# Four groups of token tiles instead of three in the first routing stage, with the last group's choice beside the first expert tiles

### What is the reference?

```python
def _L0_ffn_ref(x, Wr, br, W1, b1, W2, b2):          # 8 experts, the best 2 of each token
    scores = jnp.einsum('bsd,de->bse', x, Wr) + br
    _, topk_idx = jax.lax.top_k(scores, 2)
    indicator = jax.nn.one_hot(topk_idx, E).sum(-2)
    weights = jax.nn.softmax(jnp.where(indicator > 0, scores, neg_inf), axis=-1)
    for i in range(E):
        xi = x * indicator[..., i:i + 1]
        h = relu(einsum(xi, W1[i]) + b1[i])
        out = out + (einsum(h, W2[i]) + b2[i]) * weights[..., i:i + 1]
x = x + 0.5 * _L0_ffn_ref(_layernorm(x), ...)         # first stage; x is 4 x 1024 x 128, float32
x = x + _L0_attn_ref(_layernorm(x), ...)              # 16 heads of 8
x = x + 0.5 * _L0_ffn_ref(_layernorm(x), ...)         # second expert stage
```

### Which lines change?

The first stage has four groups, of 4, 8, 8 and 12 token tiles. The first two share one plan and cover expert tiles 0 to 4; the third covers 5 to 12, the fourth 13 to 38, as before. The third group's plan is made before expert tile 0. The last group's scores are still computed before expert tile 0, but its pick, count and place, its plan and its assignment run beside expert tiles 0 to 5. The first four token tiles are normalised by themselves, and the tiles that VectorE normalises are 0, 1 and 4 to 7. PE runs ten matmuls on the identity after the second group has been scattered, ahead of the expert tiles. The second stage keeps its order.

```diff
-SIZES = ((12, 8, 12), (16, 8, 8))
-GROUPS = len(SIZES[0])
+SIZES = ((4, 8, 8, 12), (16, 8, 8))
+GROUPS = max(len(sizes) for sizes in SIZES)
+PIECES = 3
...
+        self.pieces = g + 1 - (len(SIZES[f]) - PIECES)
+        self.plan = PIECES * f + self.pieces
...
-YOURS = 8
+DVE_NORM = (0, 1, 4, 5, 6, 7)
+ACT_NORM = tuple(t for t in range(TILES) if t not in DVE_NORM)
...
-    later = turns[0:2] + routers[0:2] + pick(1) + turns[2:4] + routers[2:3] + turns[4:5] + routers[3:5]
-    later += [("count", 1, 0), ("place", 1, None), ("plan", 0, None), ("assign", 0, None), *pick(2), ("count", 2, 0), ("place", 2, None)]
-    blocks = [routing(0), later]
+    A, B, C, last = FIRST
+    blocks = [turn(A.quads) + router(A.quads) + turn(B.quads) + pick(A.ph), router(B.quads), places(A) + pick(B.ph), places(B),
+              plan(B), turn(C.quads) + router(C.quads) + pick(C.ph) + places(C) + turn(last.quads[:2]) + router(last.quads[:1])
+              + turn(last.quads[2:]) + router(last.quads[1:]) + plan(C)]
...
-    beside = [[[("plan", 1, None), ("assign", 1, None)], [], [("plan", 2, None)], [("assign", 2, None)], [], [], [],
-               [("gates", 0, None), ("gates", 1, None)], [("gates", 2, None)]],
+    picks = pick(last.ph)
+    beside = [[picks[:1], picks[1:] + places(last)[:1], places(last)[1:], [], plan(last)[:1], plan(last)[1:], [],
+               [("gates", 0, None), ("gates", 1, None)], [("gates", 2, None), ("gates", 3, None)]],
...
-            first = FIRST[0].tiles
-            look(0, first)
-            scales(0, first)
-            for t in range(YOURS):
-                dve.tensor_scalar(XN[:, t, 0:D], X[:, t, :], mv[:, t, 0:1], rout[:, t:t + 1],
-                                  ALU.subtract, ALU.mult).then_inc(xn_ready, 1)
-            look(first, TILES)
+            one, two = FIRST[0].tiles, FIRST[0].tiles + FIRST[1].tiles
+            first_pick, second_scores, second_pick, second_place, first_plan, others = ROUTES.blocks[:6]
+            look(0, one)
+            scales(0, one)
+            apply(t for t in DVE_NORM if t < one)
+            look(one, two)
+            scales(one, two)
+            apply(t for t in DVE_NORM if t >= one)
             dve.wait_ge(consts, 4)
             dve.wait_ge(r_loaded, 16 * 2)
-            aside(ROUTES, ROUTES.blocks[0], link)
-            scales(first, TILES)
+            aside(ROUTES, first_pick, link)
+            look(two, 16)
+            aside(ROUTES, second_scores, link)
+            aside(ROUTES, second_pick, link)
+            look(16, 22)
+            aside(ROUTES, second_place, link)
+            look(22, TILES)
+            scales(two, TILES)
+            aside(ROUTES, first_plan, link)
             constants()
-            aside(ROUTES, ROUTES.blocks[1], link)
-            dve.wait_ge(xn_act, TILES - YOURS)
+            aside(ROUTES, others, link)
+            dve.wait_ge(xn_act, len(ACT_NORM))
...
             pe.wait_ge(w_copied, 1)
+            pe.wait_ge(scattered[1], FIRST[1].scattered)
+            for _ in range(10):
+                pe.matmul(bank[6][:, 0:P], ident[:, :], ident[:, :], start=True, stop=True)
             experts(0)
```

More of the change, by code:

```diff
@@ L27 @@
 NST = FULL + E - 1
-ENDS = tuple(tuple(2 * sum(sizes[:g + 1]) * P // ST - (E - 1) for g in range(GROUPS - 1)) + (NST,) for sizes in SIZES)
+ENDS = tuple(tuple(max(0, 2 * sum(sizes[:g + 1]) * P // ST - (E - 1)) for g in range(len(sizes) - 1)) + (NST,)
+             for sizes in SIZES)
 LEVELS = ((8, 16), (16, 24))
@@ L38 @@
 PAD = 16
-SEGS = GROUPS * E
+SEGS = PIECES * E
 W2_AT = HID
@@ L57, in __init__ @@
     def __init__(self, f, g):
-        self.f, self.g, self.ph = f, g, GROUPS * f + g
+        self.f, self.g, self.ph = f, g, len(SIZES[0]) * f + g
         self.tiles = SIZES[f][g]
         self.start = sum(SIZES[f][:g])
-        self.final = g == GROUPS - 1
+        self.final = g == len(SIZES[f]) - 1
+        self.pieces = g + 1 - (len(SIZES[f]) - PIECES)
+        self.plan = PIECES * f + self.pieces
         self.first = ENDS[f][g - 1] if g else 0
@@ L71, in __init__ @@
         self.scattered = 16 * 2 * sum(SIZES[i][g] for i in range(f + 1))
-PHASES = [Group(f, g) for f in range(2) for g in range(GROUPS)]
-FIRST = PHASES[:GROUPS]
-SECOND = PHASES[GROUPS:]
+        self.at = self.start if f == 0 and g < 2 else 0
+STAGE = [[Group(f, g) for g in range(len(SIZES[f]))] for f in range(2)]
+FIRST, SECOND = STAGE
+PHASES = FIRST + SECOND
 def whole(f, t):
@@ L84, in whole @@
     if t < near:
-        return ENDS[f][1] + E
+        return ENDS[f][-2] + E
     if t < far:
-        return 2 * far * P // ST + E - 1 + max(0, FIRST[1].start + FIRST[1].tiles - far if f == 0 else 0)
+        return 2 * far * P // ST + E - 1 + max(0, STAGE[f][-1].start - far)
     return NST
@@ L168, in project @@
     return items + rsqrt_of(b * BT, (b + 1) * BT)
-GATES = {(1, 12): 5}
+GATES = {(0, 3): FIRST[3].ph, (1, 12): SECOND[2].ph}
 SOON = 4
@@ L340, in routes, with turn @@
 def routes():
-    q = FIRST[1].quads[0]
-    turns = [("r_turn", n, 0) for n in range(q, q + 5)]
-    routers = [("router", n, 0) for n in range(q, q + 5)]
-    later = turns[0:2] + routers[0:2] + pick(1) + turns[2:4] + routers[2:3] + turns[4:5] + routers[3:5]
-    later += [("count", 1, 0), ("place", 1, None), ("plan", 0, None), ("assign", 0, None), *pick(2), ("count", 2, 0), ("place", 2, None)]
-    blocks = [routing(0), later]
-    r = SECOND[2].quads[0]
-    beside = [[[("plan", 1, None), ("assign", 1, None)], [], [("plan", 2, None)], [("assign", 2, None)], [], [], [],
-               [("gates", 0, None), ("gates", 1, None)], [("gates", 2, None)]],
[L352 to L355, removed]
+    def turn(quads):
+        return [("r_turn", n, 0) for n in quads]
@@ new lines, in router, with places, plan @@
+    def router(quads):
+        return [("router", n, 0) for n in quads]
+    def places(G):
+        return [("count", G.ph, 0), ("place", G.ph, None)]
+    def plan(G):
+        return [("plan", G.ph, None), ("assign", G.ph, None)]
+    A, B, C, last = FIRST
+    blocks = [turn(A.quads) + router(A.quads) + turn(B.quads) + pick(A.ph), router(B.quads), places(A) + pick(B.ph), places(B),
+              plan(B), turn(C.quads) + router(C.quads) + pick(C.ph) + places(C) + turn(last.quads[:2]) + router(last.quads[:1])
+              + turn(last.quads[2:]) + router(last.quads[1:]) + plan(C)]
@@ new lines, in routes @@
+    ahead = len(blocks)
+    r = SECOND[2].quads[0]
+    picks = pick(last.ph)
+    beside = [[picks[:1], picks[1:] + places(last)[:1], places(last)[1:], [], plan(last)[:1], plan(last)[1:], [],
+               [("gates", 0, None), ("gates", 1, None)], [("gates", 2, None), ("gates", 3, None)]],
+              [[("r_turn", r, 0)] + norm(7, "rnorm"), [("plan", SECOND[1].ph, None), ("router", r, 0)],
+               [("r_turn", r + 1, 0), ("assign", SECOND[1].ph, None)], [("router", r + 1, 0)], pick(SECOND[2].ph),
+               places(SECOND[2]), plan(SECOND[2])[:1], [], plan(SECOND[2])[1:], [],
+               [("gates", SECOND[0].ph, None), ("gates", SECOND[1].ph, None)], [], [], [], [("gates", SECOND[2].ph, None)]]]
@@ L359, in routes @@
         beside[1][29 + t // 3 if t < 16 else 35 + (t - 16) // 2].append(("close", t, None))
-    return blocks + beside[0] + beside[1], beside
+    return blocks + beside[0] + beside[1], beside, ahead
 PREFIX = Plan(first_batch(), lambda i, kind, n: 7)
@@ L365 @@
 GENERAL = Plan(general_plan(), lambda i, kind, n: 6 + i % 2, PREFIX)
-_blocks, BESIDE = routes()
-STARTING = sum(step is not None for block in _blocks[:2] for _, _, step in block)
+_blocks, BESIDE, _ahead = routes()
+STARTING = sum(step is not None for block in _blocks[:_ahead] for _, _, step in block)
 TURNS = [("r_turn", n) for n in range(TILES // 4)]
@@ L467, in build @@
         known = sb("known", [P, 2 + GROUPS, E])
-        bound_i = sb("bound_i", [P, GROUPS, E], I32)
-        bound = sb("bound", [P, GROUPS + 1, E])
+        bound_i = sb("bound_i", [P, PIECES, E], I32)
+        bound = sb("bound", [P, PIECES + 1, E])
         left = sb("left", [P, SEGS])
@@ L671, in load @@
                     N = f * NST + n
-                    for G in PHASES[f * GROUPS:(f + 1) * GROUPS]:
+                    for G in STAGE[f]:
                         if n == G.first:
-                            sp.wait_ge(planned, G.ph + 1)
+                            if G.pieces:
+                                sp.wait_ge(planned, G.plan)
                             sp.wait_ge(scattered[G.g], G.scattered)
@@ L697, in blank_ends @@
                 def blank_ends():
-                    sp.wait_ge(planned, f * GROUPS + GROUPS)
+                    sp.wait_ge(planned, STAGE[f][-1].plan)
                     for e in range(E):
@@ L706, in experts @@
                 for n in range(NST):
-                    if n + XSLOTS == PHASES[f * GROUPS + GROUPS - 1].first:
+                    if n + XSLOTS == STAGE[f][-1].first:
                         blank_ends()
@@ L752, in _ @@
```

(84 more changed lines are left out.)

### Where does the old version spend its time?

One profiled execution on the slowest core, in us unless ns is written; L12 is line 12 of the kernel. 1 busy time (PEld: TensorE's weight loads), 2 busy tenths in 40 slices (PEclk: granted clock), 3 DMA queues, 4 the chain that ended last, 5 costly groups with the idle time before them and its releaser, 6 DMA issues.

```text
span 932.8 us, 16514 instructions
## 1 busy us (share of the span) xinstructions
PE 797.6 (86%) x5445; PEld 422.7 (45%) x5445; DVE 460.4 (49%) x1739; ACT 748.7 (80%) x1019; POOL 339.2 (36%) x405
## 2 busy tenths in 40 slices
PE   3629999988688988889889888999889879999992
PEld 3527888866521222222222222222212268888881
DVE  7576322465557385323655545434443457422463
ACT  1417888845489989999999999999999947888881
POOL 3677777535601120000210002100570424775552
PEclk9999999999889999999999999999999979999996
DMA  8423433312101000000000000005111012432424
GB/s 248 116 81 87 129 90 84 114 36 68 31 19 46 2 1 1 2 1 1 2 1 2 1 1 2 1 5 177 39 53 26 30 41 59 128 92 81 149 81 136
DMA packets 65098, 52.78 MB, mean 57 GB/s; under 512 B 7846, under 2 KB 58839, under 8 KB 65008
## 3 DMA queue, kind: packets, MB, share of 16 engines
q1 hardware_dynamic: 55920, 34.73, 13.5%
q0 software_dynamic: 9088, 16.94, 5.6%
HBM read 29.56 MB, written 23.90 MB: 57 GB/s over the span
## 4 chain that ended last, share of the span: by engine, by line
PE 52%; ACT 21%; DVE 13%; issue 10%; POOL 1%; DMA 1%; ACTq 0%; SPq 0%; POOLq 0%; DVEq 0%
ACT arena L1357 21%; PE psum L1429 13%; PE psum L1442 12%; PE psum L1532 10%; PE psum L1518 4%; PE psum L1461 3%; PE psum L1494 2%; PE psum L1408 2%; PE psum L1417 2%; PE psum L1472 1%; PE psum L1489 1%; DVE oT L1051 1%; DVE X L1004 1%; POOL chosen_y L777 1%; PE psum L1467 1%
## 5 line engine op out<-in xcount | busy, mean ns | idle before, releaser
L1357 ACT ACTIVATE arena<-psum 128x1024 f32<-128x1024 f32 x512 | 474.4, 1126 | 23.9 <-PE psum L1518 23.6
L1532 PE MATMUL psum<-arena,V 128*16 128x512 f32 x2048 | 270.5, 600 | 14.4 <-DVE oT L1051 13.8
L769 POOL DMA_INDIRECT sorted_x<-XN,dest x128 | 124.4, 972 | 147.0 <-DVE dest L932 109.2
L1330 ACT ACTIVATE arena<-psum,arena 128x256 f32<-128x256 f32 x312 | 138.4, 474 | 32.2 <-PE psum L1429 32.0
L1429 PE MATMUL psum<-arena 128*128 128x256 f32 x624 | 153.1, 390 | 1.6 <-ACT arena L1322 0.9
L1442 PE MATMUL psum<-arena 128*128 128x256 f32 x624 | 150.4, 384 | 0.0
L1518 PE MATMUL psum<-weights 32*128 32x512 f16 x1024 | 101.9, 388 | 43.9 <-ACT arena L1357 38.9
L777 POOL DMA_INDIRECT chosen_y<-own,y_at x108 | 105.8, 980 | 81.2 <-DVE own L1028 56.0
L1429 PEld LDWEIGHTS psum<-arena 128*128 128x128 f32 x624 | 115.7, 196 | 16.5 <-DVE arena L1021 2.3
L1442 PEld LDWEIGHTS psum<-arena 128*128 128x128 f32 x624 | 115.0, 194 | 13.9
L786 POOL TENSOR_TENSOR sq<-qk 128x256 f32<-128x256 f32 x32 | 19.8, 618 | 221.1 <-DVE V L1105 221.1
(11 more groups left out here) (174 smaller groups left out, 761.8 us busy)
## 6 DMA issues: line engine op xcount, KB each, us to landing
xs<-sorted_x SPq DMA_DIRECT2D x78, 130.0 KB, 2.2
weights<-chosen_y SPq DMA_DIRECT2D x5, 1024.0 KB, 5.3
weights<-in_L_ffn_W_dram SPq DMA_DIRECT2D x2, 2048.0 KB, 8.9
weights<-in_L_ffn_W_dram SPq DMA_DIRECT2D x16, 256.0 KB, 6.4
sorted_x<-zeros SPq DMA_DIRECT2D x23, 130.0 KB, 5.4
X<-in_L_attn_x_dram SPq DMA_DIRECT2D x8, 256.0 KB, 4.3
sorted_x<-XN,dest POOLq DMA_INDIRECT x128, 2.3
weights<-chosen_y SPq DMA_DIRECT2D x1, 2048.0 KB, 8.4
```

Of the source, the lines that this page charges most:

```text
L769: pool.indirect_dma_start(xs_dram, bass.IndirectOffsetOnAxis(ap=dest[:, k, i:i + 1], axis=0), XN[:, i, :], None).then_inc(scattered[G.g], 16)
L1330: act.activation(hid[:, N % 2, c, :], bank[c][:, 0:ST], ACT.Relu, bias=wbuf[:, N % 2, B1_AT + c:B1_AT + c + 1]).then_inc(relu_done, 1)
L1357: act.activation(probs[:, u % PSLOTS, :], psum[:, at:at + 2, :].rearrange("p b n -> p (b n)"), ACT.Exp, scale=UNSCALE).then_inc(exp_done, 1)
L1532: mm = pe.matmul(bank[6][32 * j:32 * j + VW, :], V[:, b % 2, c, 4 * g + j, :], probs[:, u % PSLOTS, j % 2 * 512:(j % 2 + 1) * 512], start= ...
```

### How fast was the old version?

| what | value |
|---|---|
| time, median of 3 executions | 937.86 us (937.3 to 938.72) |
| the profiled execution's own time | 934.6 us |
| its span | 932.8 us, mean granted clock 0.977 |
| busy, share of the span | PE 86%, ACT 80%, DVE 49%, POOL 36% |
| first expert tile's first matmul starts | 66.96 us |
| line 1429, PE, all 624 instructions | 153.1 us busy, mean 390 ns |
| line 769, POOL scatter, 128 issues | 124.4 us busy |

### What was expected?

PE bounds the first expert stage from 90 us; ahead of it VectorE's routing chain decides tile 0's start. The terms sum to -1.5 - 1.9 + 2.5 = -0.9 us, so 936.9 us, range 932.5 to 940.8.

### Faster or slower?

Change in run time: +0.89%.

| | before | changed |
|---|---|---|
| time, median | 937.58 us (934.52 to 938.72) | 946.11 us (944.62 to 947.58) |
| the profiled execution's own time | 934.6 us | 947.58 us |
| its span | 932.8 us | 945.7 us |
| first expert tile's first matmul | 66.96 us | 68.63 us |

The changed kernel is slower: the ratio to the kernel before is 1.0089 (95% interval 1.0064 to 1.0113). Each median here is that of four executions; the ratio is an estimate of its own, so the quotient of two medians can differ from it a little. The forecast was 936.9 us, in a range from 932.5 to 940.8.

The account below looks back on a forecast made before the run.

Parts of the forecast that it names:

- start of tile 0: First expert stage: VectorE's pieces laid end to end put tile 0 at about 65.5 us, 1.5 us gained.
- warm-up (tile 0 itself): PE, tile 0's first layer: 3.75 us against tile 1's 1.75; a warm PE gives back up to 2.0, counted as 1.9.
- count beside tile 1: PE's count waits behind the second half of VectorE's pick (1.73 us); with copy and count PE loses about 2.5 us.
- tiles 3 to 38: Later expert tiles: no term in the sum; plan and assignment beside tiles 4 and 5 cost the same 1.7 us.
- The first scatter: Head of the first stage: should start some 4 us before its 27.63 us, but does not bind the start.
- VectorE's waits for scores: Head, before tile 0: much of the work put in fills time in which VectorE waited for router scores; no size given.
- 63 us for the end of the plan: VectorE's head: the third group's plan ends at about 63 us, with the pieces laid end to end.
- likelier case: Tile 0's first layer: the ten matmuls gain 1.9 us, though they may end several microseconds too early.
- The plan and assignment: Beside tiles 4 and 5: cost the same 1.7 us that they cost before tile 5 at 90.11 us.

### Why was the prediction wrong?

The largest part of the 8.5 us by which the kernel got slower: the last group's `count` on PE was put beside expert tile 1, in the same slot as the second half of the pick that it reads. VectorE starts that half only after it has copied the rows of tile 0 that PE transposes back in this slot, so PE stood idle for 2.13 us between the two layers of tile 1, and the matmuls behind the wait ran slowly. From tile 1 to tile 2 the changed kernel needed 7.92 us, the kernel before 3.91. Moving the count alone one tile later, where its pick is long done, brought 946.11 us down to 941.75 and that distance to 3.96 us.

The forecast's sum against the profile, in us, each term as the difference from the kernel before:

| term | forecast | measured | missed by |
|---|---|---|---|
| start of tile 0 | -1.5 | +1.7 | 3.2 |
| warm-up (tile 0 itself) | -1.9 | +0.4 | 2.3 |
| count beside tile 1 | +2.5 | +4.5 | 2.0 |
| tiles 3 to 38 | 0 | +2.1 | 2.1 |
| sum | -0.9 | +8.7 | 9.6 |

So the count is the largest cost, and the start of tile 0 the largest miss.

- **The wait of the count was foreseen, but mis-sized.** The forecast took 2.5 us for copy, half pick and count. That is near what they cost where the matmuls behind them kept their speed: with the third group's plan put earlier, and the count left beside tile 1, tiles 1 to 3 took 2.9 us more than in the kernel before. Left out was the granted clock, which fell behind the pause in the changed kernel. Its windows, 68 to 75 and 75 to 83 us (busy us by engine, granted clock, DMA share, GB/s), show 0.61 and 0.83, between the two levels of 1.2 and 2.4 GHz. The first of them holds tile 0's slow first layer; in the second the low part lies behind the pause, since a window from 79 to 83 us alone shows 0.66. The second layer took 2.77 us instead of 1.73, the next first layer 2.19 instead of 1.73. Measured: 4.0 us up to the start of tile 2 and 0.5 more up to tile 3.

```profile
68.00:75.00 7.00, 6.37 (x20) 5.21 (x21) 1.73 (x7) 3.70 (x7) 5.20 (x6) 0.61 0.22 68
75.00:83.00 8.00, 5.87 (x25) 4.78 (x24) 3.00 (x13) 3.52 (x7) 0.97 (x1) 0.83 0.19 52
```

- **The earlier start had the wrong sign, and this is the step that failed.** Forecast was tile 0 at about 65.5 us, measured 68.63. The pieces of VectorE's work were laid end to end with their durations from the rows of before, where the first scales (the normalisation factors of the first group's token tiles) are taken over twelve tiles and come at 7.74 us. With four tiles they come at 4.98 us, beside POOL's fill of V, a buffer of the attention stage (4.20 to 8.29 us), and stand until it ends: 3.31 us for two instructions of 0.17 each. The small first group thus gained nothing at its very start, while its extra round of scales, pick and place had to be paid. With the fill moved away tile 0 started at 65.78 us, close to the 65.5 of the forecast. So a duration was carried to a place where another engine held the instruction up. The kernel before had a small sign of it: there the same operation took 0.59 us at 7.74 us, beside the last part of the fill, and 0.21 us over more token tiles after it. The first scatter tells the same: forecast some 4 us earlier, it came 2.53 us earlier (25.10 us) and with the fill moved 5.40 (22.23 us). The Trainium skill has this in "SBUF — State Buffer", section "SBUF: two separate sides": VectorE's two-port modes and GpSimd share a pair of ports that one instruction holds whole, and the other blocks. By that page, which says in its section "Who interferes with whom" that tensor-scalar operations can enter such a mode, the trace agrees: the two blocked ones ended 0.03 us after their fills. The ports themselves stand in no trace.

- **That VectorE's waits for scores would be filled was only partly so.** The forecast said that much of the added work fills them. Up to tile 0 they came to 10.5 us in the kernel before and to 5.2 us in the changed one; of these it stood idle 0.62, 2.19 and 1.51 us for the last group's scores, with the third group's plan, which needs none of them, behind. With the plan put ahead of the scores tile 0 started at 64.44 us, 4.19 earlier, though POOL's fill still stood in the way, and the kernel took 940.67 us. How much of these waits the forecast's 63 us for the end of the plan held is not on record.

- **The warm-up was judged rightly in kind, wrongly in the likelier case.** Forecast were 1.9 us, with the doubt that the matmuls might end too early. They ended at 63.4 us, and PE idled 3.43 us before the transpose at 67.03; tile 0's first layer took 3.75 us with them and 3.72 without them. Where other edits brought tile 0 to within 1.8 us of their end, it took 1.89 to 1.97. The late start is not the only reason: with the fill moved the matmuls came earlier too, PE idled 3.60 us behind them, and the first layer took 3.75 us.

- **The plan and assignment cost what was forecast**, 1.7 us before tile 7 (from +4.92 to +6.66) instead of before tile 5. The forecast took this as neutral, and it was.

- **The rest was not foreseen.** From tile 7 to tile 31 the lag grows from 6.66 to 7.40 us in steps of at most 0.24, and from there to tile 33 by 1.27 us, where the first layer of tile 32 took 3.62 us against 3.28: a stretch at the lower clock behind a wait of 3.4 us for VectorE, which both kernels have. How long the slow part lasts differed from run to run (3.62, 2.39 and 1.89 us in kernels of the same work), and what sets it stays open.

The sum as measured at the last expert tile of the stage: 1.7 (start) + 0.4 (slow clock in tile 0) + 4.0 (count) + 0.5 (slow clock in tile 2) + 0.7 + 1.3 = 8.6, against 8.70 on the timeline. The 0.4 is no firm cost of the change: from tile 0 to tile 1 the changed kernel took 6.13 us, and 5.63 with the count moved, an edit that touches nothing before tile 1. Four groups are no loss in themselves: with the count moved and the plan ahead of the scores the kernel took 935.25 us, beside 937.74 for the kernel before.

### What carries over to other kernels?

A small step that a busy engine takes on the side belongs a slot behind the step of the other engine that feeds it. In the same slot the busy engine waits for the whole of that step, in the middle of dense work, and its own work may run slowly afterwards. Within an in-order engine, put the work that needs nothing ahead of the copies that wait for another engine: that order alone moved the start by 4.19 us here. Before small work is brought forward to the start of a kernel, look at what the other engines do at that very moment, since its duration was measured beside other neighbours. Warm-up matmuls are worth what the gap behind them leaves: compare their end with the first real matmul in the trace.

### What did the runs show of the hardware that was not expected?

A VectorE instruction on 128x4 numbers took 2.76 us beside a POOL fill of 3.51 us, and 0.17 us without it. The statistics and aggregations just ahead of it were not held: for four token tiles they took 0.87 and 0.38 us both with the fill beside them (it began within the statistics) and with the fill moved away.

A pause of PE did not always bring the lower clock. Behind the same wait of 2.13 or 2.14 us the second layer took 2.94 us in the changed kernel, 3.54 without the warm-up, 3.11 with the fill moved and 1.92 with the plan put earlier (on the timelines, where 1.89 is usual). The first three had begun tile 0 slowly (3.72 to 3.75 us), the last had not (1.97). That is one kernel against three, so whether the slow beginning decides it is not shown. In the kernel before the windows give a granted clock of 1.00 from 67 to 73 us, where the first layer took 3.75 us, over twice its usual 1.73: the duration of the matmuls, not that column, shows it there.
